# Between two halves of a fused attention and expert kernel: an earlier constant load, gate products ahead of four transposes, and a weight subtraction in thirds

## The chip, the cores and the metric

The kernel runs on one core of one Trainium2 chip. The metric is device time in microseconds (us) for one launch; three runs of the kernel before gave a median of 1572.02 us (1570.76 to 1572.73).

## The reference

The input x holds 8 batches of 512 tokens with 128 features. Two sublayers follow each other, each as x = x + layernorm(f(layernorm(x))).

The first f is attention in 16 heads of 8 features, in which each token sees only its 64 best keys (chosen by an index score of 4 heads of 64 features), and then a mixture of 4 experts (two per token) with a hidden width of 512 and a GELU.

The second f routes each token to a number of 8 experts that a small actor network picks (1 to 6). Each expert has a hidden width of 336 and computes

```
y_e = (silu(h @ gate_e.T) * (h @ up_e.T)) @ down_e.T
out = sum over e of score_e * y_e
```

The 8 x 336 = 2688 hidden rows of all experts are cut into N2 = 21 blocks of 128 rows.

## The kernel before, in words

The program is written by hand, one instruction list per engine; engines wait for each other with semaphores alone. Each matrix product is made of three matmuls on split operands: high part by high part, high by low, low by high (the helper `product`, L1142 to L1145, so that nearly all matmuls carry these lines). A high part is a rounded copy made by ScalarE, a low part is the rest, a subtraction made by VectorE (weights) or GpSimd (activations).

The first half of the program works through attention and first experts of batches 0 to 7, with the next batch's front interleaved. The second half loads its own weights over memory of the first half and then works through `blocks(b)` for each batch: for each n of the 21 blocks PE makes `gate_up(n)` (six matmuls: gate into bank S 0 or 1, up into bank S 2 or 3), ScalarE makes a SiLU (L628), VectorE multiplies it with the up product (`gu`, L1097) and with the token's score (`hs`, L1105), ScalarE rounds the result (L636), GpSimd makes the low part (L420), and three blocks later (LAG = 3) PE adds the down product `expert_sum(n - 3)` to bank V 0. `spread(k)` (L1536) is one matmul that brings scores of expert k from `wT2` into a bank of M with the constants `esel2`. `gate_up(n)` waits for the SiLU of block n - 2 (gate) and for `gu` of block n - 2 (up). Into the blocks of batch b the front of batch b + 1 is placed: statistics behind `hs` of n = 0, the normalised rows `xn` behind n = 1.

At the junction, batch 7 is the last of the first half, and the order of the work is this.

- VectorE: low parts of gate and up weights in six thirds (`weights2_low`, L914), each waiting for its high part; `expert_out(3)` (L815, L820), the last expert's share of the sum `ff_acc`; `add_experts` (L827), which adds the transposed sum in bank M 0 to `x2`; `tail_stats` (L682, L685, L832); the low part of all down weights (L1071, 2688 columns); `tail_out` (L837 four times, then L840), which normalises and adds to `x_all`.
- PE: the last products of the first experts; `expert_transpose(7)`, four transposes of `ff_acc` into M 0; the waits for constants and for gate and up low parts; `blocks(0)`. `expert_sum(0)` waits for all of the down low part.
- ScalarE: last GELUs, a copy of scores (L516), then a wait for the last down product of the first experts, the high part of the down weights (L612), and the SiLUs, whose table is loaded ahead.
- GpSimd: last low parts (L397), then the reciprocal root for `tail_out` (`power`, L380), then the low parts L420. In `blocks(0)` the next `power` stands behind the low part of block 0.
- SyncE's queue: the weights of the second half are loaded in batch 7; the constants `esel2` (L357) wait for `xmid_done`, which L840 of batch 7 sends, because the memory of `esel2` lies over `x2`.

Two semaphore waits of the junction in the code before:

```
            sp.wait_ge(xmid_done.sem, NB)                        # L356
            act.wait_ge(down_done.sem, down_done.at(NB - 1, N1)) # L610
            pe.wait_ge(consts2_in.sem, 16)
            pe.wait_ge(weights2_lo.sem, 1 + len(thirds))         # L1564
```

Of the kernel before, what the change touches and what calls it, by code (L numbers as in the profile page):

```python
# [20 lines left out]
ALU = mybir.AluOpType  # L21
# [52 lines left out]
def build(nc, x, proj, small1, w1, w2, small2, gate, up, down, cident, cmask, clow, cexp, out):  # L74
    cmask, cexp = cmask.bitcast(BF16), cexp.bitcast(BF16)
    with ExitStack() as ctx:
        scopes = [ctx]

        def sb(name, shape, dt=F32):
            return scopes[-1].enter_context(nc.sbuf_tensor(name, shape, dt))  # L80
# [177 lines left out]
        hs_sb = sb("hs_sb", [P, HR, T])  # L258
        yout = sb("yout", [P, NT, D])
        yn = sb("yn", [P, NT, D])  # L260
        esel2 = sb("esel2", [P, NS2, P], BF16)
        stats3 = sb("stats3", [P, NT, 6])
        mv3 = sb("mv3", [P, NT, 2])
        ve3 = sb("ve3", [P, NT])
        rs3 = sb("rs3", [P, NT])
        gate_hi = sb("gate_hi", [P, N2, P], F32R)
        gate_lo = sb("gate_lo", [P, N2, P], F32R)
        up_hi = sb("up_hi", [P, N2, P], F32R)
        up_lo = sb("up_lo", [P, N2, P], F32R)
        h2_hi = sb("h2_hi", [P, HR, T], F32R)  # L270
        h2_lo = sb("h2_lo", [P, HR, T], F32R)

# [33 lines left out]
        @block.sync  # L306
        def _(sp):
            sp.dma_start(x_all[:, 0, :, :], x[0]).then_inc(x_loaded.sem, 16)
            for n, (src, cols, _, _) in enumerate(SPLIT1[:2]):
                sp.dma_start(stage1[:, n, 0:cols], src).then_inc(weights_in[n].sem, 16)  # L310
            for dst, src in ((ident, cident), (tri01, cmask[0]), (causal, cmask[1]), (nbig, cmask[2][:, 0:P]),
                             (identb, cmask[2][:, P:2 * P]), (low, clow), (sm1, small1), (sm2, small2)):
                sp.dma_start(dst[:, :], src).then_inc(consts_in.sem, 16)
            sp.dma_start(esel1[:, :, :], cexp[:, 0:E1 * P].rearrange("p (e n) -> p e n", e=E1))\
              .then_inc(consts_in.sem, 16)
            with sp.Fori(1, NB) as b:
                sp.wait_ge(x_loaded.sem, x_loaded.at(b, 0))
                sp.dma_start(x_all[:, b, :, :], x[b]).then_inc(x_loaded.sem, 16)
            sp.wait_ge(staged_used.sem, 1)
            sp.dma_start(stage1[:, 0, 0:N1 * D], w2).then_inc(weights_in[0].sem, 16)  # L320

            def own_heads(b, g):
                sp.wait_ge(split_done.sem, split_done.at(b, HI + G + g + 1))
                for r in range(R):
                    h = slice(32 * r, 32 * r + 32)
                    sp.dma_start(q_m[h, g % 2, r, :].bitcast(F32), q_g[h, g, :].bitcast(F32)).then_inc(heads_in[g % 2].sem, 16)

            def shift_rows(b, g):
                sp.wait_ge(nmT_ready.sem, nmT_ready.at(b, g + 1))
                for r in range(R):  # L330
                    k = 32 * r + 3 * DH
                    sp.dma_start(q_m[k:k + 1, g % 2, r, :].bitcast(F32), nmT[r:r + 1, :].bitcast(F32)).then_inc(shift_in[g % 2].sem, 16)

            def queries(b, ahead):
                for g in range(G):
                    shift_rows(b, g)
                    if g + 2 < G:
                        sp.wait_ge(exp_ps.sem, exp_ps.at(b, NSTEP * (g + 1)))
                        own_heads(b, g + 2)
                if ahead:  # L340
                    for g in range(2):
                        sp.wait_ge(exp_ps.sem, exp_ps.at(b, NSTEP * (g + 3)))
                        own_heads(b + 1, g)

            sp.wait_ge(filled.sem, 6)
            own_heads(0, 0)
            own_heads(0, 1)
            for b in range(NB - 1):
                queries(b, True)

            sp.wait_ge(split_done.sem, split_done.at(NB - 1, NSPLIT))
            sp.wait_ge(bad_ready.sem, bad_ready.at(NB - 1, NT))
            for n, (src, cols, _, _) in enumerate(SPLIT2):
                sp.dma_start(stage2[:, n, 0:cols], src).then_inc(weights2_in[n].sem, 16)
            queries(NB - 1, False)
            sp.wait_ge(xmid_done.sem, NB)  # L356
            sp.dma_start(esel2[:, :, :], cexp[:, E1 * P:].rearrange("p (e n) -> p e n", e=NS2))\  # L357
              .then_inc(consts2_in.sem, 16)
            sp.sem_inc(stored.sem, 16)
            with sp.Fori(0, NB) as b:  # L360
                sp.wait_ge(out_ready.sem, out_ready.at(b, 1))
                sp.dma_start(out[b], yout[:, :, :]).then_inc(stored.sem, 16)
            sp.wait_ge(stored.sem, 16 * (NB + 1))
# [67 lines left out]
        def _(act):  # L431
# [175 lines left out]
            body(NB - 1, True, False, False)  # L607


            act.wait_ge(down_done.sem, down_done.at(NB - 1, N1))  # L610
            act.wait_ge(weights2_in[2].sem, 16)
            nc.scalar.copy(SPLIT2[2][2], stage2[:, 2, :]).then_inc(weights2_hi.sem, 1)  # L612

# [38 lines left out]
        def _(dve):  # L652
# [411 lines left out]
            for b in range(1, NB - 2):  # L1064
# [2 lines left out]
            body(NB - 1, True, False, False)  # L1067
            add_experts(NB - 1)
            tail_stats(NB - 1)
            dve.wait_ge(weights2_hi.sem, 2 + len(thirds))  # L1070
            nc.vector.tensor_tensor(SPLIT2[2][3], stage2[:, 2, :], SPLIT2[2][2].bitcast(F32), ALU.subtract)\  # L1071
              .then_inc(weights2_lo.sem, 1)
            tail_out(NB - 1)
            dve.wait_ge(xmid_done.sem, NB)


            y = tiles(V[:, 1, :])
# [15 lines left out]
            def blocks(b, par, tail, ahead):  # L1093
                for n in range(N2):
                    dve.wait_ge(sg_ready.sem, sg_ready.at(b, n + 1))
                    dve.wait_ge(u_ps.sem, u_ps.at(b, n + 1))
                    nc.vector.tensor_tensor(gu_sb[:, n % 2, :], sg_sb[:, n % 2, :], S[:, 2 + n % 2, :], ALU.mult)\  # L1097
                      .then_inc(gu_ready.sem, 1)
                    dve.wait_ge(gu_ready.sem, gu_ready.at(b, n + 1))
                    dve.wait_ge(s_ps.sem, s_ps.at(b, spread_of(n) + 1))  # L1100
                    if n >= HR:
                        dve.wait_ge(lo2_ready.sem, lo2_ready.at(b, n - HR + 1))
                    elif tail and n < LAG:
                        dve.wait_ge(lo2_ready.sem, lo2_ready.at(b - 1, N2 - LAG + n + 1))
                    nc.vector.tensor_tensor(hs_sb[:, slot(n, par), :], gu_sb[:, n % 2, :], M[:, spread_of(n) % 2, :], ALU.mult)\  # L1105
                      .then_inc(hs_ready.sem, 1)
                    if ahead:
                        if n == 0:
                            front_stats(b + 1)
                        elif n == 1:  # L1110
                            front_norm(b + 1)
                    if tail:
                        if n == TAIL_AT:
                            end_stats(b - 1)
                        elif n == TAIL_AT + 1:
                            end_out(b - 1)
                    if ahead:
                        if n == 7:
                            front_split(b + 1, 1 - par)
                        elif n == 11:  # L1120
                            front_route(b + 1)
                        elif n == 12:
                            front_actor(b + 1)
                        elif n == 13:
                            front_probs(b + 1)
                        elif n == 14:
                            front_rank(b + 1)
                        elif n == 15:
                            front_scores(b + 1)
                st.restart()  # L1130
# [10 lines left out]
        def _(pe):  # L1141
# [359 lines left out]
                body(b, True, True, True)  # L1501
            body(NB - 2, True, True, False)
            body(NB - 1, True, False, False)
            expert_transpose(NB - 1)


            def end(b):
# [8 lines left out]
            def blocks(b, par, tail, ahead):  # L1516
# [12 lines left out]
                        .then_inc(u_ps.sem, 1)  # L1529

                def spread(k):
                    if k >= 2:
                        pe.wait_ge(hs_ready.sem, hs_ready.at(b, last_of(k - 2) + 1))
                    elif tail:
                        pe.wait_ge(hs_ready.sem, hs_ready.at(b - 1, N2))
                    nc.tensor.matmul(M[:, k % 2, :], esel2[:, k, :], wT2[:, par, :], start=True, stop=True).then_inc(s_ps.sem, 1)  # L1536

                pe.wait_ge(wT2_ready.sem, wT2_ready.at(b, 1))
                for n in range(N2):
                    gate_up(n)  # L1540
                    if n == first_of(spread_of(n)):
                        spread(spread_of(n))
                    if n >= LAG:
                        if tail and n == TAIL_AT:
                            end(b - 1)
                        if not tail and n == LAG:
                            pe.wait_ge(weights2_lo.sem, 2 + len(thirds))
                        expert_sum(b, par, n - LAG)
                    elif tail:
                        expert_sum(b - 1, 1 - par, N2 - LAG + n)  # L1550
# [115 lines left out]
```

## Time and profile before

| what | us |
|---|---|
| median of three runs | 1572.02 (1570.76 to 1572.73) |
| the profiled execution | 1566.88 |
| its span, first to last instruction | 1564.9 |
| mean granted TensorE clock | 0.965 of full |
| PE busy | 1363.6 (87%) |
| VectorE busy | 1191.8 (76%) |
| ScalarE busy | 797.0 (51%) |
| GpSimd busy | 443.8 (28%) |

The page of the profile is one execution; instants below are us from the start of its span, engines are PE (TensorE matmuls), PEld (its weight loads), DVE (VectorE), ACT (ScalarE), POOL (GpSimd), SP (SyncE). The junction of the halves lies between about 1096 and 1126 us.

### The profile page before, as it was taken

To read this page: it belongs to the slowest core of one execution; us is meant where nothing else is said; L and a number is where in the kernel's file an instruction comes from. 1 tells how busy PE (TensorE), PEld (TensorE's weight loads), DVE (VectorE), ACT (ScalarE), POOL (GpSimd) and SP (SyncE) were. 2 spreads that over 40 slices of the span, in tenths; PEclk is the share of its full clock that TensorE was granted. 3 is DMA by queue.
4 is the path that set the end of the run, shared out by engine and by line. 5 is a ranking of instruction groups with operands and counts; after the bars stand their busy time and mean duration, and the time that the engine had idled before them with its cause. 6 is when DMAs were issued, how large, how long until landed. Compare 5 with 4: busy or idle time off the path is not lost.

```text
span 1564.9 us, 21302 instructions
## 1 busy us (share of the span) xinstructions
PE 1363.6 (87%) x7281; PEld 920.4 (59%) x7360; DVE 1191.8 (76%) x2644; ACT 797.0 (51%) x1393; POOL 443.8 (28%) x355
## 2 busy tenths in 40 slices
PE   4378988998998999899899899888699999999997
PEld 3144664574475466466466556456477776767775
DVE  5878878878977987887887886636677877787785
ACT  3114654573574465465465456337355555555553
POOL 2000040050041032023005005005454554554554
PEclk9679999999999999999999999999799999999999
DMA  4000000000000000000000003000000000000000
GB/s 149 13 1 15 8 8 13 3 14 8 8 14 8 8 14 1 15 15 1 14 8 8 15 1 120 8 8 1 11 1 8 7 1 7 8 1 8 7 7 8
DMA packets 14955, 22.51 MB, mean 14 GB/s; under 512 B 7040, under 2 KB 7808, under 8 KB 14208
## 3 DMA queue, kind: packets, MB, share of 16 engines
q1 hardware_dynamic: 14848, 21.16, 4.5%
q8 instruction: 58, 0.95, 0.3%
q14 instruction: 49, 0.40, 0.1%
HBM read 10.39 MB, written 2.10 MB: 8 GB/s over the span
## 4 chain that ended last, share of the span: by engine, by line
PE 42%; DVE 35%; issue 7%; ACT 6%; DMA 4%; POOL 3%; SPq 2%; DVEq 0%; POOLq 0%; ACTq 0%
DVE nm L800 6%; DVE sc_sb L783 4%; PE S L1143 4%; DVE m L781 4%; PE S L1145 4%; PE S L1144 4%; PE S L1248 4%; PE S L1247 4%; DVE gu_sb L1097 3%; DVE sc_sb L769 3%; PE V L1143 3%; PE S L1280 3%; DVE hs_sb L1105 3%; PE S L1281 2%; POOL h_lo L397 2%
## 5 line engine op out<-in xcount | busy, mean ns | idle before, releaser
L420 POOL TENSOR_TENSOR h_lo<-hs_sb,h_hi 128x512 fp32r<-128x512 f32 x168 | 221.5, 1319 | 212.8 <-ACT h_hi L636 211.6
L493 ACT ACTIVATE scratch<-S 128x1024 f32<-128x1024 f32 (+3 forms) x256 | 174.5, 702 | 195.2 <-PE S L1281 192.3
L800 DVE TENSOR_REDUCE nm<-S 128x2 f32<-128x256 f32 (+3 forms) x256 | 201.4, 820 | 53.1 <-PE S L1248 50.9
L397 POOL TENSOR_TENSOR h_lo<-scratch,h_hi 128x512 fp32r<-128x512 f32 x128 | 165.9, 1308 | 133.1 <-ACT scratch L554 132.2
L1248 PE MATMUL S<-k_g,q_m 128*128 128x384 f32 (+3 forms) x512 | 185.9, 448 | 8.8 <-DVE nm L800 8.7
L1097 DVE TENSOR_TENSOR gu_sb<-sg_sb,S 128x512 f32<-128x512 f32 x168 | 114.8, 683 | 97.3 <-PE S L1145 59.7
L1247 PE MATMUL S<-bad,nbig 128*128 128x128 bf16 (+3 forms) x488 | 148.6, 318 | 41.7 <-DVE nm L800 19.8
L1281 PE MATMUL S<-q_m,k_g 128*128 128x256 f32 (+3 forms) x512 | 180.2, 430 | 0.0
L389 POOL TENSOR_TENSOR ve<-ms,rms_eps 128x4 f32<-128x4 f32 x8 | 1.6, 198 | 558.1 <-ACT aoT L539 558.1
L628 ACT ACTIVATE sg_sb<-S 128x512 f32<-128x512 f32 x168 | 100.3, 597 | 114.9 <-PE S L1145 114.1
L1280 PE MATMUL S<-badT,nbig 128*128 128x256 bf16 (+3 forms) x496 | 144.0, 306 | 12.8 <-DVE nm L800 7.4
L636 ACT CAST h_hi<-hs_sb 128x512 fp32r<-128x512 f32 x168 | 103.5, 616 | 99.1 <-DVE hs_sb L1105 98.9
L781 DVE MAX8 m<-sc_sb 128x8 f32<-128x128 f32 (+3 forms) x256 | 126.5, 494 | 8.3
L1247 PEld LDWEIGHTS S<-bad,nbig 128*128 128x128 bf16 x512 | 50.8, 99 | 126.0 <-DVE nm L800 44.5
L783 DVE MATCH_REPLACE8 sc_sb<-m,sc_sb 128x128 f32<-128x128 f32 (+3 forms) x256 | 121.8, 476 | 0.0
L1280 PEld LDWEIGHTS S<-badT,nbig 128*128 128x128 bf16 x512 | 49.1, 96 | 120.9 <-issue 59.7
L1105 DVE TENSOR_TENSOR hs_sb<-gu_sb,M 128x512 f32<-128x512 f32 x168 | 115.5, 687 | 5.8
L554 ACT ACTIVATE h_hi<-S,sm 128x512 fp32r<-128x512 f32 x128 | 89.9, 703 | 46.2 <-PE S L1145 44.9
L1248 PEld LDWEIGHTS S<-k_g,q_m 128*128 128x128 f32 x512 | 106.8, 211 | 0.1
L1281 PEld LDWEIGHTS S<-q_m,k_g 128*128 128x128 f32 x512 | 100.8, 200 | 0.3
L1291 PE MATMUL V<-scratch,v_aug 128*32 128x512 f32 (+3 forms) x1024 | 92.4, 445 | 0.0
L554 ACT ACTIVATE scratch<-S,sm 128x512 f32<-128x512 f32 x128 | 89.3, 698 | 0.0
(252 smaller groups left out, 3154.4 us busy)
## 6 DMA issues: line engine op xcount, KB each, us to landing
q_m<-q_g SPq DMA_DIRECT2D x128, 64.0 KB, 2.0
x_all<-in_x SPq DMA_DIRECT2D x8, 256.0 KB, 2.7
scratch<-in_w SPq DMA_DIRECT2D x2, 1024.0 KB, 5.9
q_m<-nmT SPq DMA_DIRECT2D x128, 2.0 KB, 1.7
out<-yout SPq DMA_DIRECT2D x8, 256.0 KB, 2.0
stage<-in_gate SPq DMA_DIRECT2D x1, 1344.0 KB, 5.9
stage<-in_up SPq DMA_DIRECT2D x1, 1344.0 KB, 8.7
stage<-in_down SPq DMA_DIRECT2D x1, 1344.0 KB, 12.6
```

The lines of the kernel that those rows point to most:

```text
L397: nc.gpsimd.tensor_tensor(h_lo[:, n % HR, :], h_sb[:, n % HR, :], h_hi[:, n % HR, :].bitcast(F32), ALU.subtract).then_inc(lo_ready.sem, 1)
L420: nc.gpsimd.tensor_tensor(h2_lo[:, r, :], hs_sb[:, r, :], h2_hi[:, r, :].bitcast(F32), ALU.subtract).then_inc(lo2_ready.sem, 1)
L493: nc.scalar.activation(probs[:, e % 4, :, 0:w], S[:, 2 * p:2 * p + 2, 0:w], ACT.Exp, scale=SCALE)\
L554: last = nc.scalar.activation(dst[:, n % HR, :], S[:, n % LAG1, :], ACT.Gelu_apprx_tanh, bias=sm1[:, C_B1 + n:C_B1 + n + 1])
L781: st.add(nc.vector.max(m8[:, :], sc))
L783: st.add(nc.vector.match_replace(sc, m8[:, :], sc, MARK))
L800: nc.vector.tensor_reduce(nm[:, g, i, 2 * p:2 * p + 2], S[:, 2 * p:2 * p + 2, 0:n_i], AX.X, ALU.max, negate=True).then_inc(max_done.sem, 1)
L1105: nc.vector.tensor_tensor(hs_sb[:, slot(n, par), :], gu_sb[:, n % 2, :], M[:, spread_of(n) % 2, :], ALU.mult)\
L1247: nc.tensor.matmul(S[:, r, 0:n_i], nbig[:, :], bad[:, b % 2, i, 0:n_i], start=True, stop=False)
L1248: last = nc.tensor.matmul(S[:, r, 0:n_i], q_m[:, g % 2, r, P * i:P * i + P], k_g[:, g, 0:n_i], start=False, stop=True)
L1280: nc.tensor.matmul(S[:, r, 0:w], nbig[:, :], badT[:, j, P * j:T], start=True, stop=False)
L1281: last = nc.tensor.matmul(S[:, r, 0:w], k_g[:, g, P * j:P * j + P], q_m[:, g % 2, r, P * j:T], start=False, stop=True)
```

## The change

The constants `esel2` move in memory from a place over `x2` to a place over the masks `bad` of the first half, and their load now waits for the last score product of batch 7 (`exp_ps`) instead of `xmid_done`. Filler memory (`unused`) keeps the gate weights off `x2`. ScalarE no longer waits for the last down product of the first experts before it makes the down weights' high part. PE makes `gate_up(0)` of the second half ahead of `expert_transpose(7)`; `spread(0)`, which writes the bank that the transposes use, waits for `add_experts(7)`. On VectorE `tail_out(7)` moves behind `hs` of block 0, and the down weights' low part is made in thirds of 896 columns behind `hs` of blocks 1, 2 and 3; the down products wait for one third each, at `expert_sum` 0, 7 and 14.

```diff
--- before.py
+++ after.py
@@ -258,15 +258,16 @@
         hs_sb = sb("hs_sb", [P, HR, T])
         yout = sb("yout", [P, NT, D])
         yn = sb("yn", [P, NT, D])
-        esel2 = sb("esel2", [P, NS2, P], BF16)
         stats3 = sb("stats3", [P, NT, 6])
         mv3 = sb("mv3", [P, NT, 2])
         ve3 = sb("ve3", [P, NT])
         rs3 = sb("rs3", [P, NT])
+        unused = sb("unused", [P, 880])
         gate_hi = sb("gate_hi", [P, N2, P], F32R)
         gate_lo = sb("gate_lo", [P, N2, P], F32R)
         up_hi = sb("up_hi", [P, N2, P], F32R)
         up_lo = sb("up_lo", [P, N2, P], F32R)
+        esel2 = sb("esel2", [P, NS2, P], BF16)
         h2_hi = sb("h2_hi", [P, HR, T], F32R)
         h2_lo = sb("h2_lo", [P, HR, T], F32R)
 
@@ -353,7 +354,7 @@
             for n, (src, cols, _, _) in enumerate(SPLIT2):
                 sp.dma_start(stage2[:, n, 0:cols], src).then_inc(weights2_in[n].sem, 16)
             queries(NB - 1, False)
-            sp.wait_ge(xmid_done.sem, NB)
+            sp.wait_ge(exp_ps.sem, exp_ps.at(NB - 1, NEXP))
             sp.dma_start(esel2[:, :, :], cexp[:, E1 * P:].rearrange("p (e n) -> p e n", e=NS2))\
               .then_inc(consts2_in.sem, 16)
             sp.sem_inc(stored.sem, 16)
@@ -607,7 +608,6 @@
             body(NB - 1, True, False, False)
 
 
-            act.wait_ge(down_done.sem, down_done.at(NB - 1, N1))
             act.wait_ge(weights2_in[2].sem, 16)
             nc.scalar.copy(SPLIT2[2][2], stage2[:, 2, :]).then_inc(weights2_hi.sem, 1)
 
@@ -1067,11 +1067,12 @@
             body(NB - 1, True, False, False)
             add_experts(NB - 1)
             tail_stats(NB - 1)
-            dve.wait_ge(weights2_hi.sem, 2 + len(thirds))
-            nc.vector.tensor_tensor(SPLIT2[2][3], stage2[:, 2, :], SPLIT2[2][2].bitcast(F32), ALU.subtract)\
-              .then_inc(weights2_lo.sem, 1)
-            tail_out(NB - 1)
-            dve.wait_ge(xmid_done.sem, NB)
+
+            def down_low(c):
+                cols = slice(N3 * D * c, N3 * D * (c + 1))
+                dve.wait_ge(weights2_hi.sem, 2 + len(thirds))
+                nc.vector.tensor_tensor(SPLIT2[2][3][:, cols], stage2[:, 2, cols], SPLIT2[2][2][:, cols].bitcast(F32), ALU.subtract)\
+                  .then_inc(weights2_lo.sem, 1)
 
 
             y = tiles(V[:, 1, :])
@@ -1104,6 +1105,11 @@
                         dve.wait_ge(lo2_ready.sem, lo2_ready.at(b - 1, N2 - LAG + n + 1))
                     nc.vector.tensor_tensor(hs_sb[:, slot(n, par), :], gu_sb[:, n % 2, :], M[:, spread_of(n) % 2, :], ALU.mult)\
                       .then_inc(hs_ready.sem, 1)
+                    if not tail:
+                        if n == 0:
+                            tail_out(NB - 1)
+                        elif n <= 3:
+                            down_low(n - 1)
                     if ahead:
                         if n == 0:
                             front_stats(b + 1)
@@ -1501,7 +1507,6 @@
                 body(b, True, True, True)
             body(NB - 2, True, True, False)
             body(NB - 1, True, False, False)
-            expert_transpose(NB - 1)
 
 
             def end(b):
@@ -1529,6 +1534,8 @@
                         .then_inc(u_ps.sem, 1)
 
                 def spread(k):
+                    if not tail and k == 0:
+                        pe.wait_ge(ff_added.sem, ff_added.at(NB - 1, 1))
                     if k >= 2:
                         pe.wait_ge(hs_ready.sem, hs_ready.at(b, last_of(k - 2) + 1))
                     elif tail:
@@ -1538,13 +1545,15 @@
                 pe.wait_ge(wT2_ready.sem, wT2_ready.at(b, 1))
                 for n in range(N2):
                     gate_up(n)
+                    if not tail and n == 0:
+                        expert_transpose(NB - 1)
                     if n == first_of(spread_of(n)):
                         spread(spread_of(n))
                     if n >= LAG:
                         if tail and n == TAIL_AT:
                             end(b - 1)
-                        if not tail and n == LAG:
-                            pe.wait_ge(weights2_lo.sem, 2 + len(thirds))
+                        if not tail and (n - LAG) % N3 == 0:
+                            pe.wait_ge(weights2_lo.sem, 2 + len(thirds) + (n - LAG) // N3)
                         expert_sum(b, par, n - LAG)
                     elif tail:
                         expert_sum(b - 1, 1 - par, N2 - LAG + n)
```

## Rows read from the trace of the kernel before

**Rows 1.** Chain of work that ended last, junction: start us, us, what.
```profile
1096.97 0.67 DVE scratch L815
...
1098.42 1.13 PE M L1153 x4
...
1099.57 0.70 DVE x L827
...
1101.86 3.66 POOL rs L380
...
1105.54 1.13 DVE x L837 x4
...
1107.41 3.15 DMA esel<-in_cexp
...
1110.61 0.79 PE S L1143
```

**Rows 2.** Windows: stretch, its us, busy of PE, PEld, DVE, ACT, POOL; granted clock, DMA.
```profile
1093.00:1096.10 3.10, 1.93 (x6) 0.97 (x6) 3.10 (x3) 0.01 (x1) 2.02 (x1) 1.00 0.00 0
...
1096.60:1098.40 1.80, 0.00 (x0) 0.00 (x0) 1.73 (x3) 1.80 (x1) 0.00 (x0) 0.50 0.00 0
...
1110.60:1113.60 3.00, 2.99 (x7) 2.08 (x8) 0.00 (x0) 0.60 (x1) 0.00 (x0) 0.50 0.00 0
...
1120.00:1150.00 30.00, 30.00 (x136) 23.43 (x138) 19.69 (x39) 19.57 (x30) 15.81 (x13) 1.00 0.00 1
```

**Rows 3.** Timeline of ACT at the junction: start us, us, instruction.
```profile
1092.42 0.56 ACT L516 COPY wT<-V 24x512 bf16<-24x512 bf16 x1
1096.09 2.43 ACT L612 CAST down_hi<-stage 128x2688 fp32r<-128x2688 f32 x1 [3.10 <-PE S L1145]
1098.53 1.28 ACT L628 ACT_TABLE_LOAD   x1
```

**Rows 4.** Timeline of PE, from batch 7's last score product to block 6.
```profile
1044.89 0.31 PE L1281 MATMUL S<-q_m,k_g 128*128 128x128 f32 x1
...
1120.13 0.50 PE L1143 MATMUL S<-ht_hi,up_hi 128*128 128x512 f32 x1
...
1124.66 0.39 PE L1143 MATMUL S<-ht_hi,up_hi 128*128 128x512 f32 x1
...
1125.40 0.58 PE L1143 MATMUL V<-h_hi,down_hi 128*128 128x512 f32 x1
...
1126.29 0.60 PE L1153 MATMUL V<-ident,xn 128*128 128x128 f32 x4
```

**Rows 5.** Timeline of DVE, and of PE's weight loads (PEld), at the junction.
```profile
1101.69 2.95 DVE L1071 TENSOR_TENSOR down_lo<-stage,down_hi 128x2688 fp32r<-128x2688 f32 x1
...
1113.34 0.15 PEld L1536 LDWEIGHTS M<-wT,esel 128*128 128x128 bf16 x1 [0.52 <-issue]
...
1113.67 0.69 DVE L1097 TENSOR_TENSOR gu_sb<-sg_sb,S 128x512 f32<-128x512 f32 x1 [6.29 <-PE S L1145]
1114.40 0.69 DVE L1105 TENSOR_TENSOR hs_sb<-gu_sb,M 128x512 f32<-128x512 f32 x1
...
1117.05 0.68 DVE L1097 TENSOR_TENSOR gu_sb<-sg_sb,S 128x512 f32<-128x512 f32 x1
...
1118.37 1.11 DVE L849 TENSOR_SCALAR xn<-x_all,mv,rs 128x128 f32<-128x128 f32 x4
1119.39 0.68 DVE L1097 TENSOR_TENSOR gu_sb<-sg_sb,S 128x512 f32<-128x512 f32 x1
```

**Rows 6.** Instructions by line, whole span: ns min/median/max, first and last start, forms.
```profile
L380 POOL TENSOR_TENSOR rs<-ve,mhalf x31: 1006/1007/3646, 182.3 to 1559.2; 128x4 f32<-128x4 f32 x31
...
L420 POOL TENSOR_TENSOR h_lo<-hs_sb,h_hi x168: 1275/1302/1572, 1115.8 to 1554.0; 128x512 fp32r<-128x512 f32 x168
...
L1091 DVE TENSOR_TENSOR yout<-yn,x_all x8: 692/1261/1266, 1180.3 to 1561.7; 128x512 f32<-128x512 f32 x8
...
L914 DVE TENSOR_TENSOR gate_lo<-stage,gate_hi x3: 2052/2148/2220, 1081.7 to 1093.8; 128x896 fp32r<-128x896 f32 x3
```

## The prediction

> **What bounds the kernel now.** I read the chain of waits first, then the granted clock in windows around the place that it shows, then the engines' timelines there. The change touches one place that is passed once, the junction of the two halves, so only some 28 of 1565 us matter.
>
> In the chain [rows 1] the junction is one long string of small steps, each on another engine: VectorE ends the first experts' sum (from 1096.97), PE transposes it (1098.42, 1.13 us), VectorE adds it and takes statistics (1099.57), GpSimd takes a root (1101.86, 3.66), VectorE normalises (1105.54), SyncE's queue loads the constants (1107.41, 3.15), and only at 1110.61 does PE begin the second half. From the end of the transposes, 1099.55, to there PE does nothing: 11.1 us. The clock [rows 2] is full until PE's last product, 0.50 from 1096.6 on, and still 0.50 in the first 3.0 us of the new products, that is 1.2 GHz in place of 2.4. From 1120 to 1150 PE is busy for all 30 us, so whatever moves that stretch as a whole moves the end. My ruler is therefore the fourth down product, which starts at 1125.40 [rows 4]: how much earlier does it start?
>
> **What is removed, and what covers the rest.** The constants' load leaves the chain. Its new trigger, the last score product of batch 7, stands at 1044.89 [rows 4]; even with the 3.15 us of landing it is there some 49 us early. SyncE's queue reaches it sooner as well, and nothing but output stores stands behind it. I cost it at nothing; the cover is so long that it can't be lost. ScalarE's high part of the down weights (2.43 us) now starts after the copy at 1092.42 + 0.56, ends at about 1095.4, and the SiLU table load (1.28) behind it at 1096.7 [rows 3]; the first SiLU is wanted after 1098, so both stay hidden with over 1 us to spare, and would cost that lateness if not.
>
> The root of 3.66 us is not a long root: all 31 of its kind have a median of 1.007 and a minimum of 1.006 [rows 6]. Here it started beside the down weights' subtraction of 2.95 us (1101.69 to 1104.64) [rows 5] and ended 0.88 after that. With the subtraction gone from there it takes 1.0, and now lies beside the 1.4 us of `gu` and `hs` of block 0, so it leaves the path. Four costs come in their place: the gate products stand ahead of the transposes, and `tail_out`, then three thirds, stand between the multiplications of blocks 0 to 3 on VectorE.
>
> **The sum, step by step,** on the clock of the profiled execution.
>
> 1. PE starts `gate_up(0)` when the last third of the up weights is done, 1096.97. The clock fell at 1096.6 after a stretch that is the same in both kernels, so I take 1.2 GHz: six matmuls as now, 1110.61 to the next weight load at 1113.34 [rows 1, 5], 2.73 us, to 1099.7. The sum is ready at 1098.37, so the transposes wait 1.3 us for PE. If the clock stays up, the six take some 1.5 us (0.23 each, as 1125.40 to 1126.29 has four matmuls, the spread among them [rows 4]) and the transposes wait nearly nothing.
> 2. The transposes: 1.13 at 1.2 GHz [rows 1], 0.60 at 2.4 [rows 4]. The clock came back 3.0 us after such work began [rows 2], which would be 1100.0; I take 0.60, to 1100.4. Ends: 1099.1 (clock never low) and 1100.9.
> 3. Addition and statistics: 1099.57 to 1101.69, 2.12 [rows 1, 5], to 1102.5.
> 4. `gu` and `hs` of block 0: 1.41 (1113.67 to 1114.40 + 0.69) [rows 5], to 1103.9; the product and its SiLU are long ready. The spread's new wait, for the addition at 1101.1, holds `gate_up(1)` to `gate_up(3)` behind it on PE; block 1's products (1.4) then end near 1102.8 and are wanted by VectorE at 1108.3 only.
> 5. `tail_out`: 1105.54 to 1107.41, 1.87 [rows 1], with GpSimd now at work beside it. Its last addition has a twin in the second half's output, four scalings and then an addition of 512 columns, which takes 0.69 alone and 1.26 in the median [rows 6]. I take those 0.57 more (ends: 0, and a whole 1.30 of GpSimd's subtraction), to 1106.3.
> 6. Statistics of the next batch: from `gu` of block 0 to that of block 1 now 3.38, less the 1.41 [rows 5], 1.97, to 1108.3.
> 7. `gu` and `hs` of block 1: 1.32 (1117.05 to 1118.37) [rows 5], to 1109.6.
> 8. First third: 2.95 / 3 = 0.98, to 1110.6; a subtraction of the same 896 columns took 2.15 beside GpSimd [rows 6], which is the other end. I take 0.98, since GpSimd's last work is done by then. The first down product waits for this third, and the gate product of block 4 behind it; both (1.4) end by 1112.1, ahead of step 10.
> 9. Normalised rows: 1.02 (1118.37 to 1119.39) [rows 5]. GpSimd's subtraction of block 1 (1.30) [rows 6] is asked for while the third runs, so I take it as standing ahead: 2.32 (ends 1.02 and 2.32), to 1112.95.
> 10. `gu` of block 2 ends 0.7 later, 1113.65, and frees the bank for the up product of block 4. That product started at 1120.13, and the ruler followed 5.27 later [rows 4]: 1118.95. On VectorE the next two pairs and thirds, 2 x (1.32 + 0.98) + 0.70, end `gu` of block 4 at 1118.25; PE wants it at 1113.7 + 4.53 (1120.13 to 1124.66) = 1118.2. So these two thirds just fit; at 2.15 each they would cost 2.3.
>
> The ruler moves from 1125.40 to 1119.0: **6.4 us earlier**. The profiled execution took 1566.88 (span 1564.9 and 2.0 around it), so 1560.5; it lies 5.1 below the median of the runs, and against the median the forecast is 1572.02 - 6.4 = 1565.6 us. Bounds of the sum: clock never low and no collisions, 1.3 + 0.6 + 1.3 better, 9.6 gained; each collision at its worst, 0.5 + 0.7 + 1.2 + 2.3 worse, 1.7 gained.
>
> **The rivals.**
>
> *GpSimd in the way.* VectorE becomes the bound of the first blocks: each third meets a subtraction of GpSimd, as the three thirds of the gate weights did at 2.05 to 2.22 [rows 6]. For it: the thirds stand right where GpSimd is handed its next work. Against: GpSimd's share comes after ScalarE's rounding of 0.6, when a third is mostly done. Gain 6.4 - 1.2 - 2.3 = 2.9, time 1569.1. The Trainium skill, "SBUF — State Buffer", section "Who interferes with whom", has it that an instruction of VectorE with two SBUF inputs and one of GpSimd that reads SBUF shut each other out whole, the first comer winning; the trace agrees with its 3.65 against 1.007. By that rule the order of arrival decides.
>
> *The clock stays up.* A pause of PE of 0.9 us in place of 2.3 could leave 2.4 GHz in force: step 1 and 2 end at 1099.1, gain 7.7, time 1564.3. Against: the fall came 0.5 us after PE's last product.
>
> *The clock stays down: slower.* PE is busy for only 1.93 of 3.10 us before the fall [rows 2], and after it PE's work is about as thin: some 6.7 us of products between 1099.7 and 1113.7. If 1.2 GHz then holds on, each block of nine products costs 9 x (0.43 - 0.23) = 1.8 more. After 3.6 blocks the gain is gone; held through the six blocks 4 to 9 it costs 10.8, and the time is 1576.4. Against: from 1113.7 PE's work is gapless, and of such work the clock came back after 3.0 us [rows 2]. The Trainium skill, "TensorE: Matmul & The Clock Gate", section "What's actually happening", calls the low clock the default that sustained activity lifts; the trace agrees, 0.50 to 1113.6 and 1.00 after 1120.
>
> *The load isn't early.* If SyncE's queue reached the constants only beside the first products, PE would still wait up to 3.15 for them: gain 3.2, time 1568.8. The queue's waits are all on things done before 1045, so this is nearly shut out.
>
> **How the numbers follow.** Forecast 0.58, GpSimd in the way 0.18, clock up 0.14, clock down 0.07, load late 0.03. A measurement of this kernel can tell about 0.2%, 3.1 us, from no change. Faster by more: 0.58 + 0.14, half of 0.18, and 0.02 of the late load, 0.83. Slower by more: 0.05 of the clock that stays down. The same: the other 0.12. The range goes from all bounds at their best, 1572.02 - 9.6 = 1562.4, to the first rival with a little of the worst of step 2, a gain of 2.5: 1569.5; that leaves out the clock that stays down and part of the others, under 2 in 10.
>
> **What would show it.** Right: no PE wait for constants; the root near 1.0 us; transposes near 1099.7 at 1.2 GHz; `gu` of block 2 near 1113; the fourth down product near 1119; the rest unchanged but shifted. Thirds of 0.98 speak for step 8, of 2.1 for the first rival. The forecast is wrong if PE waits for `gu` of blocks 3 and 4 by over a microsecond each, if the clock is 0.50 past 1117, or if the stretch after 1130 is no longer the same.

## The result and the profile after

The changed kernel takes 1560.92 us in the median of five runs (1559.56 to 1565.11); the kernel before, run beside it, 1570.76 (five runs, 1569.28 to 1572.73). The ratio is 0.9944, 95% interval 0.9927 to 0.996: faster, by more than the forecast of 6.4 us and below the low end of its range, 1562.4. The profiled execution took 1560.3, span 1558.3, granted clock 0.964.

Two executions of one kernel differ everywhere a little, so from here on I use the **length of the ruler**: from the end of the first experts' last product (taken as 0.4 us after its last matmul starts, as matmuls overlap and their recorded ends are modelled) to the start of the fourth down product. In the trace of before it is 29.35 us (1096.05 to 1125.40), in that of after 22.17 (1098.59 to 1120.76): 7.18 shorter. The rest of the span is 1535.6 before and 1536.2 after.

The chain of waits of the kernel after, at the junction (start us, us, what), answers to [rows 1]:

```profile
1097.18 0.79 PE S L1149
...
1101.38 0.87 PE M L1159 x4
1102.28 0.70 DVE x L827
...
1104.40 0.70 DVE gu_sb L1098
...
1105.81 1.04 DVE x L837 x4
1106.87 1.64 DVE x_all L840
...
1111.15 1.09 DVE down_lo L1074
```

The load of 3.15 us and the root of 3.66 are gone. From the addition (L827) to the first third of the down weights (L1074) the chain stays on VectorE; before, it changed engine at almost each step.

SyncE's queue, in its timeline, issues the load where the prediction put it, some 53 us ahead of the junction:

```profile
1045.02 0.35 SPq L358 DMA_DIRECT2D esel<-in_cexp  x1
```

ScalarE's timeline answers to [rows 3]. The cast ends at 1096.47 and the table load at 1097.77; the first SiLU waits 2.37 us for its gate product, not for the table, so both are hidden:

```profile
1094.04 2.43 ACT L612 CAST down_hi<-stage 128x2688 fp32r<-128x2688 f32 x1
1096.49 1.28 ACT L628 ACT_TABLE_LOAD   x1
...
1100.14 0.60 ACT L628 ACTIVATE sg_sb<-S 128x512 f32<-128x512 f32 x1 [2.37 <-PE S L1151]
```

PE's timeline answers to [rows 4]:

```profile
1098.20 0.63 PE L1151 MATMUL S<-h_hi,w_lo 128*128 128x512 f32 x1
1098.62 0.63 PE L1149 MATMUL S<-ht_hi,gate_hi 128*128 128x512 f32 x1
...
1101.18 1.05 PE L1159 MATMUL M<-ident,scratch 128*128 128x128 f32 x4
...
1110.57 0.79 PE L1149 MATMUL S<-ht_hi,up_hi 128*128 128x512 f32 x1 [3.42 <-DVE gu_sb L1098]
...
1120.76 0.58 PE L1149 MATMUL V<-h_hi,down_hi 128*128 128x512 f32 x1
```

The first gate product follows the last product of the first experts without a pause. PE's one long wait is now 3.42 us, for `gu` of block 1, which frees the bank of block 3's up product.

VectorE's timeline answers to [rows 5]:

```profile
1102.28 0.69 DVE L827 TENSOR_TENSOR x<-x,M 128x512 f32<-128x512 f32 x1 [1.94 <-PE M L1159]
...
1105.73 1.11 DVE L837 TENSOR_SCALAR x<-x,mv,rs 128x128 f32<-128x128 f32 x4
1106.87 1.64 DVE L840 TENSOR_TENSOR x_all<-x_all,x 128x512 f32<-128x512 f32 x1
...
1111.15 1.08 DVE L1074 TENSOR_TENSOR down_lo<-stage,down_hi 128x896 fp32r<-128x896 f32 x1
1112.15 2.07 DVE L849 TENSOR_SCALAR xn<-x_all,mv,rs 128x128 f32<-128x128 f32 x4
1114.15 0.67 DVE L1098 TENSOR_TENSOR gu_sb<-sg_sb,S 128x512 f32<-128x512 f32 x1
```

Only the first of these waits for anything. Two cost more than before: the addition L840 takes 1.64 instead of some 0.7, and the normalised rows 2.07 instead of 1.11.

By line over the whole span (ns min/median/max), to compare with [rows 6]: no root is long any more, and the three thirds are all short.

```profile
L381 POOL TENSOR_TENSOR rs<-ve,mhalf x31: 1006/1007/1011, 182.4 to 1552.7; 128x4 f32<-128x4 f32 x31
...
L1074 DVE TENSOR_TENSOR down_lo<-stage,down_hi x3: 1084/1084/1085, 1111.2 to 1117.8; 128x896 fp32r<-128x896 f32 x3
```

Windows of after, with the columns of [rows 2]: two stretches at the low clock, and between them the ruler's whole length.

```profile
1095.80:1102.60 6.80, 5.45 (x15) 3.68 (x13) 4.04 (x5) 2.55 (x3) 1.32 (x1) 0.50 0.00 0
...
1109.50:1116.20 6.70, 5.55 (x12) 3.48 (x12) 6.60 (x15) 1.74 (x4) 2.41 (x2) 0.50 0.00 0
...
1098.59:1120.76 22.17, 17.85 (x59) 12.30 (x59) 19.55 (x44) 6.21 (x12) 7.70 (x6) 0.76 0.00 0
```

And the ruler's length in the kernel before:

```profile
1096.05:1125.40 29.35, 15.76 (x58) 11.09 (x60) 19.95 (x44) 10.64 (x15) 11.26 (x7) 0.71 0.05 15
```

This pair says where the time came from. VectorE (third pair of numbers) has as many instructions, 44, and nearly the same work, 19.95 and 19.55 us. It was idle for 29.35 - 19.95 = 9.40 us, of which 6.29 was the one wait of its first `gu` [rows 5] behind the load and block 0's products; it is idle for 2.62 now. The 7.18 us that the ruler lost are 6.78 of VectorE's idleness and 0.40 of its work.

### The profile page after: what moved, and what is told of

Read it like the earlier page. It is cut to its first block, busy times and chain, and to the rows that moved or that the text cites. A ratio compares the mean times of both kernels' runs of the same rounds, so it can differ in the third digit from the quotient of the medians.

```text
span 1558.3 us, 21305 instructions
## 1 busy us (share of the span) xinstructions
PE 1365.3 (88%) x7281; PEld 923.3 (59%) x7360; DVE 1191.8 (76%) x2646; ACT 796.4 (51%) x1393; POOL 441.5 (28%) x355
## 4 chain that ended last, share of the span: by engine, by line
PE 45%; DVE 33%; issue 7%; ACT 6%; DMA 4%; POOL 3%; SPq 2%; DVEq 0%; POOLq 0%; another core or an unknown queue 0%; ACTq 0%
DVE nm L800 6%; PE S L1149 5%; DVE sc_sb L783 4%; PE S L1151 4%; PE S L1150 4%; DVE m L781 4%; PE S L1254 4%; PE S L1253 4%; PE V L1149 3%; DVE sc_sb L769 3%; DVE gu_sb L1098 3%; PE S L1286 3%; POOL h_lo L398 3%; PE S L1287 2%; PE V L1151 2%
```

## The experiments

Each edit is shown against the kernel before or after as said. The ruler's lengths, VectorE's idleness in them (length less busy time, by windows) and the times:

| kernel | ruler us | VectorE idle us | median us (runs) | ratio to before, 95% |
|---|---|---|---|---|
| before, four profiles | 29.35, 29.42, 30.23, 28.82 | 9.40 (first) | 1570.84 (52) | |
| after, three profiles | 22.17, 22.30, 21.63 | 2.62 (first) | 1562.80 (18) | 0.9944, 0.9949, 0.9949 |
| `e1_const` | 22.48 | 3.40 | 1563.6 (6) | 0.9954, 0.9939 to 0.9968 |
| `e2_transposes_first` | 21.51 | | 1561.65 (5) | 0.9937, 0.9924 to 0.995 |
| `e3_tail_ahead` | 21.79 | | 1563.34 (6) | 0.9949, 0.9935 to 0.9962 |
| `e5_one_piece` | 24.22 | | 1564.04 (12) | 0.9957, 0.9943 to 0.9971 |
| `e6_clock` | 21.24 | | 1560.6 (6) | 0.9931, 0.9914 to 0.9949 |
| `e7_late_load` | 29.34 | 10.04 | 1570.21 (12) | 0.9995, 0.9983 to 1.0007 |
| `e8_best` | 20.60 | | 1561.94 (6) | 0.995, 0.9931 to 0.997 |
| `e9_third_early` | 20.67 | | 1559.77 (6) | 0.9928, 0.9909 to 0.9947 |
| `e10_all` | 18.79 | 0.58 | 1560.58 (6) | 0.9936, 0.9918 to 0.9954 |

**The early load alone.** The kernel before, with the constants over the masks and their load behind the last score product; all orders stay.

```diff
-        esel2 = sb("esel2", [P, NS2, P], BF16)
...
+        unused = sb("unused", [P, 880])
...
+        esel2 = sb("esel2", [P, NS2, P], BF16)
...
-            sp.wait_ge(xmid_done.sem, NB)
+            sp.wait_ge(exp_ps.sem, exp_ps.at(NB - 1, NEXP))
...
+                    if not tail and k == 0:
+                        pe.wait_ge(ff_added.sem, ff_added.at(NB - 1, 1))
```

> Only the constants move in memory and are loaded early; the order on every engine is that of the kernel before, and only the spread of the first block waits for the addition. Ruler: from the end of the first experts' last product to the start of the fourth down product, 29.35 us in the kernel before and 22.16 in the changed one. Theory (the string of steps on VectorE is what is left once the load is gone): the first multiplication starts right behind tail_out, 11.3 us after the first experts' last product in place of 17.6, everything after it as before, so the ruler is about 23.1 and the time some 6 us below the kernel before; gate products ahead and thirds are then worth only about 1 us together. Rival (every part earns its own): only the 3.15 us of the load are saved, ruler 26.2, and the other parts bring 4.

Its chain of waits:

```profile
1104.61 0.70 DVE x L828
...
1106.90 3.66 POOL rs L381
1110.58 1.13 DVE x L838 x4
1111.73 0.70 DVE x_all L841
1112.46 0.70 DVE gu_sb L1098
```

The root still takes 3.66 us beside the down weights' subtraction, and yet the ruler is 22.48: 7.0 below the mean of before (29.46) and within 0.5 of the mean of after (22.03). `gu` follows `tail_out` with no wait, so the 6.29 us are gone. Of the rest of the 7.0, up to 0.9 is no gain of the edit: in the first profile of before the last third of the up weights still ran after the last product (to 1096.98), and here it had ended (1101.14) before the ruler starts (1101.66). So the one edit carries nearly all of the gain; ScalarE's earlier cast, which has no run of its own, isn't in it. The changes of order take the first multiplication from 10.8 us after the last product to 5.8, and the time is given back by the fourth down product: the thirds and `tail_out` that no longer stand ahead of it stand between the multiplications of blocks 0 to 3.

**The transposes back ahead of the gate products.** The kernel after, with one line moved.

```diff
             body(NB - 1, True, False, False)
+            expert_transpose(NB - 1)
...
-                    if not tail and n == 0:
-                        expert_transpose(NB - 1)
```

> The changed kernel with the four transposes back ahead of the first gate products. Theory (the transposes are on the path, the gate products are not): the addition comes 0.8 to 1.3 us earlier and the ruler falls from 22.16 to about 21.1; the time is up to 1 us below the changed kernel. Rival (the gate products ahead are what earns): the ruler rises by the 2.6 us of the gate products at 1.2 GHz, to 24.8.

Its ruler is 21.51, 0.5 below after's mean and 0.1 below after's shortest. The gate products ahead of the transposes don't help; that they hold up the sum, as step 1 of the prediction had it, would cost about half a microsecond, of the size of what after's own ruler varies by. The times, 1561.65 and 1562.80, can't be told apart.

**`tail_out` back ahead of block 0.** The kernel after, with:

```diff
             tail_stats(NB - 1)
+            tail_out(NB - 1)
...
                     if not tail:
-                        if n == 0:
-                            tail_out(NB - 1)
-                        elif n <= 3:
+                        if 1 <= n <= 3:
```

> The changed kernel with tail_out back ahead of the first block's multiplications, thirds as changed. Theory (VectorE's sum of work is the bound, so its order matters little): VectorE waits 1.0 us for the root but loses the collision of 0.9 us in the last addition; ruler 22.0 to 22.6. Rival (moving tail_out off the path earns its 1.9 us and the root): ruler 24.5 to 25.

21.79, a little under what was expected: a move that leaves the same work on VectorE ahead of the ruler's end moves it by 0.2, less than after's own ruler varies.

**The kernel after once more, unchanged.**

> The changed kernel again, beside the others on one chip. Theory (the junction earns 7.2 us, and what the runs showed beyond it is scatter of clock dips elsewhere): ruler 22.2 within 0.8, time 6 to 8 us below the kernel before. Rival (the gain in the runs is larger than the junction of the two profiles shows, since the junction of the kernel before is slower in most runs than in its profile): time 9 to 11 us below, with the same ruler.

The ruler is 22.30, the rest of the span 1542.3, 6.1 longer than in the first profile of the same kernel. The junction repeats well and the rest doesn't; that opened the question that the last four runs below are for.

**The down weights' low part in one piece** behind `hs` of block 1 of the kernel after.

```diff
-                cols = slice(N3 * D * c, N3 * D * (c + 1))
+                cols = slice(0, N2 * D)
...
-                        elif n <= 3:
-                            down_low(n - 1)
+                        elif n == 1:
+                            down_low(0)
```

> The changed kernel with the down weights' low part in one piece of 2688 columns behind the second multiplication. Theory (VectorE's work up to the third multiplication sets the ruler): two more thirds, 1.96 us, ahead of the third multiplication, so the up product of block 4 comes 2 us later; ruler 24 to 24.5. Rival (only VectorE's sum of work up to the fifth multiplication counts, and it is the same): ruler 22.2.

24.22, or 2.2 over after's mean. VectorE's timeline shows `gu` of block 2 at 1118.11, behind the whole piece:

```profile
1113.25 2.95 DVE L1074 TENSOR_TENSOR down_lo<-stage,down_hi 128x2688 fp32r<-128x2688 f32 x1
1116.12 2.08 DVE L849 TENSOR_SCALAR xn<-x_all,mv,rs 128x128 f32<-128x128 f32 x4
1118.11 0.68 DVE L1098 TENSOR_TENSOR gu_sb<-sg_sb,S 128x512 f32<-128x512 f32 x1
```

Two thirds of a 2.95 us piece are 1.97, and that is what the cut is worth once the work stands there.

**The clock kept up.** The kernel after with products whose results nobody reads: four in each of the last blocks of the first experts, where PE would wait for the low part of the block, and twelve at block 3 of the second half.

```diff
+                    if not ahead and n >= 13:
+                        pe.wait_ge(h_ready.sem, h_ready.at(b, n + 1))
+                        for _ in range(4):
+                            nc.tensor.matmul(S[:, n % LAG1, :], w2_hi[:, 0, :], ...)
...
+                    if not tail and n == 3:
+                        for _ in range(12):
+                            nc.tensor.matmul(V[:, 0, :], gate_hi[:, 0, :], ht_hi[:, par, :], start=True, stop=True)
```

> The changed kernel with idle matmuls into banks that nobody reads: four ahead of each of the last three products of the first experts, twelve between the gate and the up product of block 3, where PE waited 1.1 and 3.4 us. Theory (the low clock at the junction costs what its products take longer): clock 1.00 through the junction, six gate and up products in 1.5 instead of 2.6 us, transposes 0.6 instead of 1.05; ruler 20.3 to 21.0. Rival (VectorE and GpSimd bound the junction, the clock costs nothing): ruler 22.2; and if the idle matmuls stand in the way, 23.

The windows of this kernel show the clock full through the junction, where the first profile of after had 0.50 in both stretches:

```profile
1096.00:1099.50 3.50, 3.50 (x16) 2.43 (x14) 3.50 (x3) 3.48 (x4) 2.52 (x2) 1.00 0.00 0
...
1110.00:1116.00 6.00, 3.68 (x14) 2.02 (x12) 5.90 (x14) 1.12 (x2) 2.42 (x2) 1.00 0.00 0
```

The three profiles of after differ here: the first low stretch lasted 6.8 us in the first, was shorter in the second and missing in the third, and only the second stretch stands in all three. The Trainium skill, "TensorE: Matmul & The Clock Gate", section "What's actually happening", says that the throttled state is the default and that activity releases it; the 1.00 here against 0.50 in the second stretch of all three profiles of after agrees. The ruler is 21.24, 0.8 shorter than after's mean and 0.4 shorter than the third profile's 21.63. PE's timeline shows the gate product 1.03 us late for another reason, the last third of the up weights on VectorE, as in that third profile:

```profile
1100.57 0.47 PE L1149 MATMUL S<-ht_hi,gate_hi 128*128 128x512 f32 x1 [1.03 <-issue]
...
1102.05 0.60 PE L1159 MATMUL M<-ident,scratch 128*128 128x128 f32 x4
```

**The thirds, but the load late.** The kernel after with the transposes first and `tail_out` ahead again, as in before, and the load waiting for `xmid_done` again. Of the change there remain the thirds, ScalarE's earlier cast and the constants' new place in memory.

```diff
-            sp.wait_ge(exp_ps.sem, exp_ps.at(NB - 1, NEXP))
+            sp.wait_ge(xmid_done.sem, NB)
...
+            tail_out(NB - 1)
```

> Thirds as in the changed kernel, transposes ahead of the gate products, tail_out ahead of the first block, and the constants' load waiting for the addition of tail_out again, with PE's wait for it ahead of the first gate product. So the thirds without the early load. Theory (the early load is what earns): the load stands on the path again, addition ends near 8 us after the first experts' last product, 3.2 of load, gate products at 1.2 GHz; first multiplication at 14 to 15, ruler 27 to 28.5, gain 1 to 2. Rival (taking the down weights' subtraction out of the root's way is a large part): ruler 24 to 25.

Its chain of waits:

```profile
1106.55 1.02 POOL rs L381
1107.59 1.12 DVE x L837 x4
1108.74 0.70 DVE x_all L840
1109.46 3.29 DMA esel<-in_cexp
1112.80 0.80 PE S L1148
```

The root is down to 1.02, and PE reaches the constants 12.06 us after the last product (1100.74 to 1112.80) instead of 14.56 (1096.05 to 1110.61, [rows 1]). The ruler is 29.34 all the same: from the first gate product to the fourth down product it takes 17.28 instead of 14.79, as the thirds are now in there. VectorE is idle for 10.04 of the 29.34. I had expected 27 to 28.5, and that was still too much: without the early load the shorter root is worth nothing here, and neither is the constants' new place by itself.

**Three combinations.** The first has the transposes ahead, the fillers of the clock experiment, and `tail_out` between `gu` and `hs` of block 0:

```diff
+                    if not tail and n == 0:
+                        tail_out(NB - 1)
...
                     if not tail:
-                        if n == 0:
-                            tail_out(NB - 1)
-                        elif n <= 3:
+                        if 1 <= n <= 3:
```

The second has the transposes ahead and the first third in the pause in which VectorE waits for them:

```diff
+            down_low(0)
             add_experts(NB - 1)
             tail_stats(NB - 1)
...
-                        elif n <= 3:
+                        elif 2 <= n <= 3:
```

The third is the second with the fillers.

> The changed kernel with transposes ahead of the gate products, the idle matmuls of the run on the clock, and tail_out between the two multiplications of block 0, where GpSimd has no work yet. Theory: transposes 0.7 earlier, clock 1.0 more, collision of 0.95 avoided for 0.3 of waiting; ruler 19 to 20.5, time 1.5 to 3 below the changed kernel. Rival (the clock costs nothing): ruler 21 to 21.5.

> The changed kernel with the transposes ahead of the gate products, and the first third of the down weights' low part right behind the sum of the first experts, where VectorE otherwise waits 0.8 to 1.9 us for the transposes. Theory (VectorE's string of steps up to the third multiplication is the junction's length): the third's 0.98 leaves the string, and the normalised rows stand ahead of GpSimd's second subtraction instead of behind it, another 1.0; ruler 19.5 to 20.5 after 21.5 with the transposes alone. Rival (PE and its clock bind by now): ruler 21.0 to 21.5.

> The same with the idle matmuls of the run on the clock. Theory: 0.9 less again, ruler 18.6 to 19.8, time 3 us below the changed kernel, though the scatter of clock dips outside the junction, 2 to 3 us, can hide that. Rival: the ruler as without the idle matmuls.

The rulers are 20.60, 20.67 and 18.79; the first two came out just above what was expected, the third inside it. VectorE's timeline of the third shows a third in the pause, and the normalised rows, which started ahead of GpSimd's next subtraction:

```profile
1099.24 1.09 DVE L1072 TENSOR_TENSOR down_lo<-stage,down_hi 128x896 fp32r<-128x896 f32 x1
1100.25 0.68 DVE L827 TENSOR_TENSOR x<-x,M 128x512 f32<-128x512 f32 x1
...
1109.14 1.11 DVE L849 TENSOR_SCALAR xn<-x_all,mv,rs 128x128 f32<-128x128 f32 x4
```

And its windows, over the ruler's length, show VectorE busy for 18.21 of 18.79 us:

```profile
1097.60:1116.39 18.79, 16.66 (x69) 11.95 (x72) 18.21 (x44) 5.82 (x11) 7.76 (x6) 1.00 0.00 0
```

There is hardly any idleness left there to take. Between the second and the third the fillers are the only difference, and the ruler is 1.9 shorter with them; the clock is 1.00 over the whole of it. A ruler 3.2 us shorter than after's should show as 0.2% of the run, but the medians of these three (1559.77 to 1561.94) lie 0.9 to 3.0 below 1562.80, and the intervals of their ratios to before overlap with after's. `e9_third_early` has the lowest median; that it beats the kernel after isn't shown.

**The rest of the span.** To learn whether the time outside the junction belongs to the kernel or to the execution, the kernel after and the kernel before were run again, unchanged.

> The changed kernel a third time, beside these two. Theory (the junction is steady and the rest scatters with the clock dips): ruler 22.2 within 0.4; what lies outside the ruler differs from 1536.2 and 1542.3 of its other two profiles and goes with the time at 1.2 GHz there; time 6 to 8.5 us below the kernel before. Rival: time again 9 to 10 below, so that the first five runs were no scatter.

> The kernel before, profiled again. Theory (the junction is steady, the rest scatters): ruler 29.4 within 0.8. Rival (the kernel before stays at 1.2 GHz longer at the junction in other executions than in its first profile): ruler 30 to 32.

> The kernel before, profiled a third time, with the same two expectations: ruler 29.4 within 0.8, or 30 to 32.

> The kernel before, profiled a fourth time, with the same two expectations: ruler 29.4 within 0.8, or 30 to 32.

The three repeats of before have rulers of 29.42, 30.23 and 28.82 and spans of 1569.1, 1575.7 and 1565.2; the first had 29.35 and 1564.9. The repeat of after has 21.63, a little further from 22.17 than expected. Outside the ruler before takes 1535.6, 1539.7, 1545.4 and 1536.4 (mean 1539.3), after 1536.2, 1542.3 and 1538.4 (mean 1539.0): no effect of the change shows there, and two executions of one kernel lie up to 10 us apart there. Windows of two stretches far from the change, in the repeat of before with the longest span:

```profile
616.00:620.00 4.00, 4.00 (x18) 2.62 (x18) 1.94 (x4) 0.58 (x1) 0.00 (x0) 0.57 0.00 0
742.00:746.00 4.00, 4.00 (x20) 2.56 (x18) 2.24 (x4) 0.57 (x1) 0.00 (x0) 0.60 0.02 5
```

and in the first profile of before:

```profile
616.00:620.00 4.00, 3.51 (x19) 2.09 (x19) 3.52 (x4) 0.53 (x3) 0.00 (x0) 1.00 0.02 2
742.00:746.00 4.00, 3.86 (x21) 2.35 (x20) 3.62 (x6) 1.83 (x5) 0.00 (x0) 1.00 0.01 2
```

The same code met 0.57 and 0.60 in one execution and 1.00 in the other. Over all 16 profiles the time outside the ruler goes with the time at 1.2 GHz outside it, 0.29 us for each, correlation 0.89. No experiment switched those dips, so that they cause the scatter stays open.

## Why the prediction missed

The mechanism was right: the load left the path, its cover held, and the junction became shorter. The time came out 1565.6 - 1560.92 = 4.7 us below the forecast and 1.5 below the range. Four terms make it up:

| term | us |
|---|---|
| level of before: 1572.02 in three runs, 1570.84 in 52 | 1.2 |
| the junction: 7.4 (29.46 - 22.03, means) instead of 6.4 | 1.0 |
| rest of the gain of all runs (1570.84 - 1562.80 = 8.0, less 7.4) | 0.6 |
| the first five runs of after, 1560.92, under the median of 18, 1562.80 | 1.9 |

**The step that failed is "How the numbers follow".** It set the junction's bounds on a median of three runs and took the sum for the range of the time. Profiles of the kernel before alone have spans from 1564.9 to 1575.7 with rulers that differ by 1.4; a median of few runs carries some 1 to 2 us of that, and the range had no term for it. The prediction saw that its own profiled execution lay 5.1 us below the median, and treated it as an offset, not as a measure of the scatter. Against the medians of all runs the forecast is 2.8 too high, and 1562.80 lies just inside the range. That the forecast for the profiled execution, 1560.5, meets the 1560.3 of after's first profile is luck: the spans of after's other two profiles are 1.7 and 6.3 longer.

**The term of the sum that was mis-sized** is the way from the last product to the addition, the start of step 1 with steps 1 and 2. The prediction has 4.3 us for it (0.92, 2.73 and 0.65); the three profiles of after took 3.7, 2.9 and 3.1. PE was to begin 0.92 us after the last product, when the last third of the up weights is done [rows 1]. In the first two profiles of after that third was done before the last product ended, and PE began after 0.03 (1098.59 to 1098.62) and 0.04. In the third it was 1.03, but there the clock was up, and the six gate and up products took 1.49 in place of 2.73. So both the start and the clock change between executions; each needed both ends, not one value. The premise that the stretch before is the same in both kernels did not hold for the clock: it fell 0.5 us after the last product in the first profile of before, and 2.8 us ahead of its end in that of after. The steps, in the first profile of after:

| step | predicted us | measured us |
|---|---|---|
| 1 gate product to transposes | 2.73 | 2.56 |
| 2 transposes to addition | 0.65 | 1.10 |
| 3 addition and statistics | 2.12 | 2.12 |
| 4 `gu`, `hs` of block 0 | 1.41 | 1.33 |
| 5 `tail_out` | 2.44 | 2.71 |
| 6 statistics | 1.97 | 1.38 |
| 7 `gu`, `hs` of block 1 | 1.32 | 1.33 |
| 8 first third | 0.98 | 1.00 |
| 9 normalised rows | 2.32 | 2.00 |
| 10 `gu` of block 2 to the ruler | 6.0 | 6.61 |

Step 2 was wrong in its clock here: the transposes ran at 1.2 GHz (1.05 us), as the clock came back only at 1102.6; in the two repeats they took the predicted 0.60. Step 10 was too short in all three profiles: 6.61, 7.55 and 6.62 us instead of 6.0. Step 6 was too long because 1.97 carried the stretched 0.83 us of an instruction that ran beside GpSimd; it took 0.17 here. In this profile the errors nearly cancel, which is luck: 21.94 from step 1 on was predicted and 22.14 measured, but 22.26 and 20.61 in the repeats.

The rivals. *GpSimd in the way* didn't happen to the thirds, which took 1.08 each; the meeting fell on the additions and scalings instead. *The clock stays up* didn't happen in the first profile of after; in the third the granted clock was 1.00 up to 1109.4, and the ruler, 21.63, is 0.5 and 0.7 shorter than the other two, not 1.3. With fillers that hold the clock up in the second stretch too, the ruler was 0.8 shorter than after's mean, and 1.9 shorter between the second and the third combination. *The clock stays down* didn't happen as a lasting state; a second low stretch of 6.7 us (1109.5 to 1116.2), which stands in all three profiles of after and which no step foresaw, is in the measured steps 7 to 10. *The load isn't early* is shut out by 1045.02, and the experiment with the late load shows what the load on the path costs: all of the gain. The rival had put half of the gain on a load that comes only beside the first products, which no run tried.

What the prediction didn't see is the simple account. It priced ten steps where one comparison would have done: VectorE was idle for 9.40 us of the ruler, and a load of constants with the products behind it held 6.29 of them. The experiment with the load alone shows that this is nearly all of the gain; the other edits move work about on an engine that is by then idle for only 2 to 3 us of the ruler.

## What to carry to other kernels

At a junction of many small steps, first add up what the engine that will be the bound does there, and how long it is idle: removing the wait behind that idleness is worth about its length, while putting one move of the order back was worth 0.2 to 0.5 us here, no more than the ruler varies by. Order counted where work came off from ahead of the multiplication that PE waits for: 2.2 us for the thirds against the one piece, and perhaps 0.8 for the first third in VectorE's pause. Take a range from the bounds of the sum and from the scatter of whole executions, since a median of three or five runs of a kernel of 1.6 ms was off by 1 to 2 us here. To judge an edit of a few microseconds, measure the stretch that it touches; the rulers of the kernel before repeated within 1.4 us where its spans differed by 10.8.

## What the runs showed of the hardware

The addition L840 was expected to take 0.57 us more beside GpSimd's subtraction, and took 0.95 more. The subtraction was handed out while VectorE's four scalings ran. GpSimd's timeline of the kernel after:

```profile
1106.54 1.43 POOL L421 TENSOR_TENSOR h_lo<-hs_sb,h_hi 128x512 fp32r<-128x512 f32 x1 [0.96 <-ACT h_hi L636]
...
1111.96 1.41 POOL L421 TENSOR_TENSOR h_lo<-hs_sb,h_hi 128x512 fp32r<-128x512 f32 x1 [0.96 <-ACT h_hi L636]
```

The first began at 1106.54 beside the scalings (to 1106.84), took 1.43 instead of the usual 1.30, and ended at 1107.97; the addition, recorded from 1106.87, ended at 1108.51, or 0.54 after it. The second began 0.19 ahead of the normalised rows, whose four scalings then took 2.07. In the last combination the order is the other way round: the scalings began at 1109.14, 0.82 ahead of this subtraction of GpSimd's timeline, and took 1.11:

```profile
1109.96 1.45 POOL L421 TENSOR_TENSOR h_lo<-hs_sb,h_hi 128x512 fp32r<-128x512 f32 x1 [0.96 <-ACT h_hi L636]
```

In `e3_tail_ahead` and `e8_best`, where the addition stands ahead of GpSimd's first subtraction, it took 0.69.

The Trainium skill, "SBUF — State Buffer", section "Who interferes with whom", says that scalings by a scalar on VectorE can take both pairs of ports and then contend with GpSimd, and that the order of issue decides who blocks. The 2.07 behind the subtraction and the 1.11 ahead of it agree.
